# An audio tower (pooling, attention, mixture of experts): filler and shared products moved in the fill and the drain, one expert's split and the last down product reordered

### Which function is being tuned?

```python
def _L0_tok_ref(x, w):            # pairs of frames: softmax over the two, channel by channel
    ...
    scores = jnp.einsum('bnpc,cd->bnpd', window, w)
    weights = jax.nn.softmax(scores, axis=2)
    return jnp.sum(weights * window, axis=2)          # (64, 62, 192)

def _L0_attn_ref(x, w_qkv, b_qkv, w_l, b_l, w_w, b_w, w_proj, b_proj):
    ...
    attn = jnp.einsum('bhnd,bhmd->bhnm', q, k)
    attn = jnp.einsum('bhnm,hg->bgnm', attn, w_l) + b_l[None, :, None, None]
    attn = jax.nn.softmax(attn, axis=-1)
    attn = jnp.einsum('bhnm,hg->bgnm', attn, w_w) + b_w[None, :, None, None]
    out = jnp.einsum('bhnm,bhmd->bnhd', attn, v).reshape(Bq, Nq, Cq)
    return out @ w_proj + b_proj

def _L0_ffn_ref(hidden_states, gate_weight, Wg, Wu, Wd, Ws_g, Ws_u, Ws_d):
    ...
    scores = jax.nn.sigmoid(x @ gate_weight.T)
    capacity = math.ceil(n / E * TOP_K)               # 496 of 3968 tokens, 16 experts
    topk_score, topk_ids = jax.lax.top_k(scores.T, capacity)
    xg = x[topk_ids]
    gate = jax.nn.silu(jnp.einsum('ecd,efd->ecf', xg, Wg))
    up = jnp.einsum('ecd,efd->ecf', xg, Wu)
    out = jnp.einsum('ecf,edf->ecd', gate * up, Wd)
    out = out * topk_score[..., None]
    y = jnp.zeros((n, d), x.dtype).at[topk_ids.reshape(-1)].add(out.reshape(-1, d))
    ...
    shared = jax.nn.silu(hidden_states @ Ws_g.T) * (hidden_states @ Ws_u.T) @ Ws_d.T
    return y + shared

h = _L0_tok_ref(x, L0_tok_w)
h = h + _L0_attn_ref(_layernorm(h), ...)
h = h + _L0_ffn_ref(_layernorm(h), ...)
```

### What was edited?

In the fill, filler products halve in width (256 columns in place of 512, into bank 7 in place of bank 3) and there are more of them: 8 and 8 for 4 and 4 in the first two places, then 4 for 1, and new groups of 3 in steps 0 and 1 and at the end of step 0. In the drain, the first gate product of the shared FFN goes into step 31, to bank 5; the others, and their activations on ScalarE and VectorE, move ahead by up to one step; the gate product of group 1 goes into step 33. The search does 3 rounds in its first group and 4 in the second, and the first group's counts sit one slot later. The copy of `oT` is one instruction in place of two. Expert 1's split is issued ahead of expert 0 on ScalarE, and half of it on VectorE. The last down product begins piece 0 with five chunks and piece 1 with three before it waits for the sixth activation.

```diff
--- before.py
+++ after.py
@@ -55,7 +55,7 @@
 SE = EXPERTS // SETS
 PARTS = LO // GROUP
 SEARCH = 13
-ROUNDS = (4, 3, 3, 3)
+ROUNDS = (3, 4, 3, 3)
 SEARCH_GROUPS = len(ROUNDS)
 FIRST_GROUP = 1
 ROUTE_GROUP, HOT_GROUP, IDS_GROUP = (FIRST_GROUP + SEARCH_GROUPS + n for n in range(3))
@@ -237,10 +237,11 @@
         ps_hT = bank[6][0:HC, 0:KC * TT].rearrange("p (k n) -> p k n", k=KC)
         ps_pool = bank[6][0:TT, 256:256 + C]
         ps_o = bank[7][0:SP_, 0:C]
-        ps_oT = bank[7][0:HC, 0:KC * SP_].rearrange("p (k n) -> p k n", k=KC)
+        ps_oT = bank[7][0:HC, 0:KC * VR].rearrange("p (k n) -> p k n", k=KC)
         ps_r = bank[7][0:TT, 256:256 + C]
 
         ps_g, ps_u, ps_y, ps_x = bank[0:2], bank[2:4], bank[4:6], bank[6:8]
+        ps_g_first = [bank[5]] + ps_g
 
 
         tok_loaded = sem("tok_loaded")
@@ -662,7 +663,8 @@
 
                 act.wait_ge(sh_g_mm, n + 1)
                 count_ge(act, sh_act, n - 1)
-                nc.scalar.activation(silu[b][:], ps_g[b][:, 0:GT], ACT.Silu).then_inc(sh_silu, 1)
+                gate = ps_g_first[0] if n == 0 else ps_g[b]
+                nc.scalar.activation(silu[b][:], gate[:, 0:GT], ACT.Silu).then_inc(sh_silu, 1)
 
             def exponentials_by_head(t, p):
 
@@ -727,10 +729,9 @@
                     t, p = i - 1, (par + 1) % 2
                     act.wait_ge(oT_mm, upto(t, 0))
                     count_ge(act, r_mm, upto(t, -2))
-                    for s in range(SEQS):
-                        ins = nc.scalar.copy(oT[p][0:HC, :, s * WIN:(s + 1) * WIN],
-                                             ps_oT[:, :, s * SECOND:s * SECOND + WIN])
-                    ins.then_inc(oT_ready, 1)
+                    nc.scalar.copy(oT[p][0:HC].rearrange("p k (s m) -> p k s m", s=SEQS),
+                                   ps_oT.rearrange("p k (s m) -> p k s m", s=SEQS)[:, :, :, 0:WIN]
+                                   ).then_inc(oT_ready, 1)
                 if live(i, -2):
                     t, p = i - 2, par
                     act.wait_ge(gate_mm, upto(t, 0))
@@ -749,13 +750,17 @@
                     nc.scalar.activation(row[p][:, C:ROW], tanh_of(t), ACT.Copy, bias=0.5, scale=0.5
                                          ).then_inc(score_ready, 1)
             for i in range(LEAD, LAST):
+                if i == TILES:
+                    shared_silu(0, 0)
+                if i == TILES + 1:
+                    shared_silu(1, 1)
+                    shared_silu(2, 0)
                 step(i, i % 2)
-                if i >= TILES:
-                    shared_silu(i - TILES, (i - TILES) % 2)
+            shared_silu(FC_SH, 1)
             act.wait_ge(score_mm, 1)
             nc.scalar.activation(score[:], ps_score, ACT.Copy, bias=0.5, scale=0.5).then_inc(score_done, 1)
 
-            for n in range(FC_SH * FIRST_GROUP, FC_SH * IDS_GROUP):
+            for n in range(FC_SH * FIRST_GROUP + 1, FC_SH * IDS_GROUP):
                 shared_silu(n, n % 2)
 
             def split_high(e, p, m):
@@ -796,12 +801,12 @@
                     count_ge(act, y_mm, GROUP * (e - 1))
                 nc.scalar.copy(act_hi[p][:, f, :], act_full[f % 2]).then_inc(act_hi_ready, 1)
 
-            def expert(e, p, last=False):
+            def expert(e, p, first=False, last=False):
                 expert_silu(e, 0)
                 expert_silu(e, 1)
                 act_high(e, p, 0)
                 act_high(e, p, 1)
-                if not last:
+                if not first and not last:
                     split_high(e + 1, 1 - p, 0)
                     split_high(e + 1, 1 - p, 1)
                 expert_silu(e, 2)
@@ -818,12 +823,14 @@
 
             act.wait_ge(sh_base, GROUPS)
             x_high(0, 0)
+            split_high(1, 1, 0)
+            split_high(1, 1, 1)
 
             act.wait_ge(sh_base, 2 * GROUPS)
             act.wait_ge(sh_act, FC_SH * GROUPS)
             act.wait_ge(sh_y_mm, 2 * GROUPS)
             split_down(0, 0)
-            expert(0, 0)
+            expert(0, 0, first=True)
             expert(1, 1)
             with by_two(act, 2, EXPERTS - 2) as e:
                 expert(e, 0)
@@ -910,6 +917,8 @@
                     dve.wait_ge(hnT_ready, upto(t, 0))
                     dve.tensor_reduce(hnT[p][0:HC, :, :, WIN], hnT[p][0:HC, :, :, 0:WIN], AX.X,
                                       ALU.add).then_inc(hsum_ready, 1)
+                if i >= TILES and i < TILES + 2:
+                    shared_act(i - TILES, i - TILES, 0, i - TILES)
                 if live(i, 0):
                     dve.wait_ge(s_mm, 2 * upto(i, 0))
                     greatest(par, 1)
@@ -964,8 +973,7 @@
 
             for i in range(LEAD, LAST):
                 step(i, i % 2)
-                if i >= TILES:
-                    shared_act(i - TILES, (i - TILES) % 2, 0, i - TILES)
+            shared_act(2, 0, 0, 2)
 
             dve.wait_ge(score_done, 1)
 
@@ -1044,7 +1052,13 @@
 
             for g in range(SEARCH_GROUPS):
                 def search(k):
-                    if k // 2 < ROUNDS[g]:
+                    if g == 0 and k == 0:
+                        try_steps(0)
+                    if g == 0 and k in (2, 4, 6):
+                        keep_steps(k // 2 - 1)
+                    if g == 0 and k in (3, 5):
+                        try_steps(k // 2)
+                    if g > 0 and k // 2 < ROUNDS[g]:
                         (try_steps, keep_steps)[k % 2](sum(ROUNDS[:g]) + k // 2)
                 shared_group(FIRST_GROUP + g, search)
 
@@ -1145,10 +1159,11 @@
                                       ).then_inc(down_lo_ready, 1)
 
             def x_low(e, p):
-                dve.wait_ge(x_hi_ready, 2 * e + 2)
+                dve.wait_ge(x_hi_ready, 2 * e + 1)
                 count_ge(dve, u_mm, FC_EXP * (e - 1))
                 dve.tensor_tensor(x_lo[p][:], ps_x[0][0:MAIN, 0:CAP], x_hi[p][:].bitcast(F32),
                                   ALU.subtract).then_inc(x_lo_ready, 1)
+                dve.wait_ge(x_hi_ready, 2 * e + 2)
                 dve.tensor_tensor(x_rem[p][REM:2 * REM], ps_x[1][0:REM, 0:CAP], x_rem[p][0:REM].bitcast(F32),
                                   ALU.subtract).then_inc(x_lo_ready, 1)
 
@@ -1170,6 +1185,8 @@
             shared_out(7, 1, 0)
             x_low(0, 0)
             shared_out(7, 1, 1)
+            split_low(1, 1, 0)
+            split_low(1, 1, 1)
             for piece in range(IN_PIECES, IN_PIECES + DOWN_PIECES):
                 split_low(0, 0, piece)
 
@@ -1211,7 +1228,7 @@
 
             def expert(e, p, first=False, last=False):
                 def weights(piece):
-                    if not last:
+                    if not last and not (first and piece < 2):
                         split_low(e + 1, 1 - p, piece)
 
                 def rows_out(j):
@@ -1267,8 +1284,8 @@
             def busy(times):
 
                 for _ in range(times):
-                    nc.tensor.matmul(bank[3].rearrange("p (a n) -> p a n", a=4), ident[:],
-                                     ident[:].unsqueeze(1).to_broadcast([128, 4, 128]), start=True, stop=True)
+                    nc.tensor.matmul(bank[7][:, 0:256].rearrange("p (a n) -> p a n", a=2), ident[:],
+                                     ident[:].unsqueeze(1).to_broadcast([128, 2, 128]), start=True, stop=True)
 
             def mixed_scores(p, b):
 
@@ -1292,7 +1309,7 @@
             def first_shared(f, gate, up):
 
                 if gate:
-                    shared_in(0, f, f % 2, f, wsg_sb, ps_g, sh_g_mm)
+                    shared_in(0, f, f % 2 if f else 0, f, wsg_sb, ps_g if f else ps_g_first, sh_g_mm)
                 if up:
                     shared_in(0, f, f % 2, f, wsu_sb, ps_u, sh_u_mm)
 
@@ -1300,12 +1317,13 @@
                 if i == TILES:
 
                     pe.wait_ge(prob_ready, TILES)
-                    first_shared(0, True, False)
                     pe.wait_ge(probT_ready, TILES)
                     first_shared(0, False, True)
+                    first_shared(1, True, False)
                 if i == TILES + 1:
                     first_shared(1, False, True)
                     first_shared(2, True, False)
+                    shared_in(1, FC_SH, 1, 0, wsg_sb, ps_g, sh_g_mm)
                 if live(i, 0):
                     t, p = i, par
                     pe.wait_ge(q_ready, upto(t, 0))
@@ -1313,6 +1331,8 @@
                     pe.wait_ge(ks1_ready, upto(t, 0))
                     count_ge(pe, prob_ready, upto(t, -1))
                     mixed_scores(p, 0)
+                if i == 0 or i == 1:
+                    busy(3)
                 if live(i, 1):
                     t, p = i + 1, (par + 1) % 2
                     pe.wait_ge(hn_ready, upto(t, 0))
@@ -1322,6 +1342,12 @@
                     ins.then_inc(hnT_mm, 1)
                 if live(i, 0):
                     mixed_scores(par, 1)
+                if i == TILES - 1:
+
+                    pe.wait_ge(v1_ready, TILES)
```

(72 more changed lines are left out.)

### What did one profiled run look like?

The page is one execution under the profiler, slowest core; times in us unless marked ns, Lnnn a source line. Parts: engine busy times, 40 slices in busy tenths (PEclk is TensorE's granted clock), DMA queues, the critical chain, the costliest instruction groups (busy, mean ns, idle before and its releaser), DMA issues.

```text
span 878.3 us, 16054 instructions
## 1 busy us (share of the span) xinstructions
PE 839.2 (96%) x4954; PEld 640.6 (73%) x4954; DVE 648.2 (74%) x1377; ACT 414.4 (47%) x1228; POOL 472.0 (54%) x389
## 2 busy tenths in 40 slices
PE   7899999999999999888999998999999999999993
PEld 3566666666666666555656777898988888888883
DVE  4678888888888888826767537888888787788862
ACT  2456666666666666521111216555555555555530
POOL 3456666666666666600000042576666677677664
PEclk9589999999999999999999999999999999999998
DMA  4521111111111111000010056566665555666532
GB/s 100 133 63 45 49 45 47 47 45 46 48 44 47 45 47 28 11 10 22 19 34 20 18 122 168 125 139 138 139 138 137 135 135 138 148 147 152 97 29 22
DMA packets 70671, 68.59 MB, mean 78 GB/s; under 512 B 34319, under 2 KB 58640, under 8 KB 70609
## 3 DMA queue, kind: packets, MB, share of 16 engines
q1 hardware_dynamic: 29442, 54.82, 22.8%
q0 software_dynamic: 40960, 12.99, 10.7%
q10 hardware_dynamic: 206, 0.01, 0.0%
HBM read 55.08 MB, written 12.44 MB: 77 GB/s over the span
## 4 chain that ended last, share of the span: by engine, by line
PE 85%; issue 6%; DVE 3%; ACT 2%; POOL 2%; DMA 1%; POOLq 0%; DVEq 0%; SPq 0%; ACTq 0%
PE bank L1264 58%; PE bank L1579 8%; PE bank L1382 6%; PE bank L1581 4%; PE bank L1390 2%; PE bank L1533 1%; ACT oT L731 1%; PE bank L1321 1%; PE bank L1270 1%; POOL vs L369 1%; PE bank L1521 1%; PE bank L1398 1%; PE bank L1347 1%; DMA xp_in<-in_xp 1%; DVE ks L858 0%
## 5 line engine op out<-in xcount | busy, mean ns | idle before, releaser
L624 POOL DMA_INDIRECT out_h<-base,idx_s x64 | 142.7, 2230 | 76.7 <-DVE base L1194 47.6
L790 ACT ACTIVATE silu<-bank 128x496 f32<-128x496 f32 x96 | 56.1, 585 | 127.7 <-PE bank L1264 127.0
L1579 PE MATMUL bank<-w_down,act_hi 128*124 128x384 f32 x384 | 109.9, 357 | 2.2 <-DVE act_lo L1209 2.2
L1202 DVE TENSOR_TENSOR act_sh<-silu,bank 128x496 f32<-128x496 f32 x96 | 64.3, 670 | 58.9 <-PE bank L1264 51.0
L1264 PE MATMUL bank<-ks,qT 128*64 128x372 f32 (+3 forms) x512 | 98.2, 504 | 2.9 <-issue 1.8
L1581 PE MATMUL bank<-w_down,act_lo 128*124 128x192 f32 x384 | 96.6, 252 | 0.0
L534 POOL TENSOR_TENSOR ks<-kT,mix_in 64x1488 f32<-64x1488 f32 x32 | 85.3, 2666 | 20.4 <-ACT kT L703 19.8
L605 POOL DMA_INDIRECT xg<-rows_scratch,idx_g x56 | 73.6, 1315 | 29.4 <-issue 27.5
L1264 PE MATMUL bank<-x_hi,w_hi 128*128 128x496 f32 x192 | 75.8, 395 | 3.0 <-DVE act_sh L1202 1.7
L1264 PE MATMUL bank<-x_hi,w_lo 128*128 128x496 f32 x192 | 74.7, 389 | 0.0
L1264 PE MATMUL bank<-x_rem,w_hi 128*128 128x496 f32 x192 | 74.3, 387 | 0.0
(11 more groups left out here) (170 smaller groups left out, 1917.9 us busy)
## 6 DMA issues: line engine op xcount, KB each, us to landing
raw_in<-in_w_main SPq DMA_DIRECT2D x16, 768.0 KB, 5.2
raw_in<-in_w_rem SPq DMA_DIRECT2D x32, 384.0 KB, 7.3
raw_down<-in_wd SPq DMA_DIRECT2D x16, 576.0 KB, 5.0
xT_in<-in_xT SPq DMA_DIRECT2D x32, 186.0 KB, 2.4
xp_in<-in_xp SPq DMA_DIRECT2D x32, 186.0 KB
rows_scratch<-row SPq DMA_DIRECT2D x32, 100.8 KB
out_h<-base SPq DMA_DIRECT2D x8, 372.0 KB
out_h<-base,idx_s POOLq DMA_INDIRECT x64, 7.0
```

The source lines that it names most:

```text
L624: pool.indirect_dma_start(out=out_rows, out_offset=bass.IndirectOffsetOnAxis(ap=idx_s[p][:, j:j + 1].bitcast(U32), axis=0), in_=yo[p][:, j ...
L790: nc.scalar.activation(silu[f % 2][:], ps_g[f % 2][:, 0:CAP], ACT.Silu).then_inc(silu_ready, 1)
L1202: dve.tensor_tensor(act_full[f % 2], silu[f % 2][:], ps_u[f % 2][:, 0:CAP], ALU.mult).then_inc(act_ready, 1)
L1579: nc.tensor.matmul(ps_y[j % 2][0:SLOTS, 0:2 * C], act_hi[p][:, f, slots], w_down[p][:, f].rearrange("p a c -> p (a c)"), start=(f == 0), s ...
```

### How long did it take before?

| | before |
|---|---|
| time, median of 3 (range) | 881.18 us (880.25 to 882.47) |
| profiled execution: its time, its span | 880.75 us, 878.3 us |
| TensorE (PE) busy | 839.2 us, 96% of the span |
| VectorE (DVE), ScalarE (ACT), GpSimd (POOL) busy | 74%, 47%, 54% |
| TensorE waits named from 0 to 60 us | 2.6, 1.8, 1.6 (two), 1.1, 0.5, 0.5 us |
| granted clock, 16 to 20, 20 to 24, 24 to 48, 48 to 50 us | 1.00, 0.66, 0.50, 0.86 |
| granted clock, 368 to 372, 372 to 376, 376 to 380, 396 to 400 us | 1.00, 0.60, 0.97, 0.59 |
| ScalarE at expert 1's split, VectorE at its four pieces | 530.00 us for 2.86 us, 531.52 us for 3.56 us |
| 24 products of `vs` and `probT` at 383.30 us; 4 of `hn2T` and `wsg_sb` at 378.00 us | 2.17 us; 1.83 us |
| longest TensorE wait in expert 0, for `act_sh` | 1.7 us |
| starts of GpSimd's last four scatters | 863.18, 865.71, 868.20, 870.70 us |

### Faster or slower?

Change in run time: -1.4%.

| | before | after |
|---|---|---|
| time, median (range) | 880.71 us (878.5 to 882.47, 4 runs) | 866.56 us (865.46 to 868.39, 4 runs) |
| ratio (95% interval) | 1 | 0.986 (0.9831 to 0.9889) |
| profiled execution: time, span | 880.75 us, 878.3 us | 866.01 us, 864.2 us |

The change makes the kernel 14.2 us faster by the medians. The ratio is an estimate of its own and not their quotient (0.984); by its interval the gain is 9.8 to 14.9 us. The granted clock, averaged over the span, rose from 0.973 to 0.988. To see where the 14.1 us between the two profiled spans lie, cut both traces at the same instructions of TensorE. All are in us: the first two columns are starts, the next two the length of the stretch that ends there, and the last is what the changed kernel gained in it.

The account below looks back on a forecast made before the run. TensorE was taken to bound the kernel almost everywhere, with gains only where it waits or runs at the lower clock. 6.5 + 6.5 + 0 + 1.4 = 14.4 us off 881.2; it took 13.7, to 867.5 us, range 862 to 875.

Parts of the forecast that it names:

- Fill: Steps 0 and 1: filler in TensorE's gaps keeps the clock up; 4 us and 2.5 us gained, 6.5 us in all.
- Drain: After the steady tiles: first gate product fills the wait for row, later products run ahead of their activations; 6.5 us gained.
- Expert 1's split: Expert 0: TensorE waits 1.7 us, but ScalarE may stand at expert 1's weight load before expert 0's first silu; counted 0.
- Tail: Last down product: only the sixth chunk waits, so piece 0 ends 1.4 us sooner and the four scatters follow.
- The strongest way to slower: Filler fails to hold clock, costing 3 us; ScalarE's weight wait costs 3 us; drain only moves waits: 886 us.

### Why was the prediction right, and where its steps were off?

The prediction was 867.5 us (862 to 875); its sum was 14.4 us off the kernel before, of which it took 13.7 without saying why. Measured were 866.56 us, 14.2 us off. The main cause of the gain is that TensorE, which bounds this kernel, waits less and no longer drops to its lower clock for long at both ends of the attention part: 9.1 us in the drain, and most of the 6.9 us ahead of it, by the two traces. With the filler alone the kernel took 871.67 us against 879.34 us; with everything but the filler it took 873.02 us against 879.95 us.

**Fill: forecast 6.5 us, measured 6.9 us up to tile 31, but not by the forecast's terms.** The step said that filler in TensorE's gaps would hold the clock, and that steps 0 and 1 would then be set by VectorE's softmax chain and gain 4 and 2.5 us. The mechanism held. In the changed kernel the granted clock was 1.00 from 16 to 56 us, where it had been 0.50 from 22 to 48 us; TensorE then waited 0.7 us for VectorE's `prob`, and the scores of tile 1 began at 30.46 us, 0.1 us after VectorE had ended the `ks` product that stands behind its softmax. The Trainium skill, "TensorE: Matmul & The Clock Gate", Part 1, says that the clock gate follows how busy the array has been lately; this case's traces agree, as the same products took 1.48 us behind dense filler and 2.75 us behind gaps.

The sizes were other ones. Step 0 gained 2.4 us and step 1 gained 5.9 us, 8.3 us together. Then 2.7 us were lost again in the next two steps: behind a 1.27 us wait for `hn` the changed kernel's clock fell, to 0.61 from 58 to 60 us and 0.53 from 60 to 62 us. Over the 27 tiles behind them 1.1 us were gained, and these are not the filler's. The prediction had put nothing for the `oT` copy, which is one instruction in place of two and the only thing that differs in those steps. From tile 6 to tile 31 the three kernels with two copies took 272.2, 272.3 and 272.2 us, the five with one copy 271.2, 270.5, 270.7, 270.6 and 270.9 us, so that this copy is worth 1.0 to 1.7 us. What the filler is worth is seen at tile 6: three executions with the old filler were there at 85.4, 83.6 and 84.4 us, four with the new one at 79.6, 77.5, 81.0 and 78.1 us, which is 5.5 us between the means. In the second of the old ones the clock fell only at about 29 us, and in the third of the new ones it was 0.50 from 32 to 36 us.

**Drain: forecast 6.5 us, measured 9.1 us.** The mechanism was right, the size too small. The first gate product, moved into the 2.50 us wait for `row`, was worth 3.5 us by itself, and what it did was more than the step said. In the kernel before the clock fell twice in the drain, to 0.50 at 374 us and at 398 us; with this one product moved it stayed at 1.00 to the end of the drain. So the 24 products behind the wait for `row` took 2.17 us in place of 3.29 us and the six transposes 0.87 us in place of 1.37 us. And behind the 1.70 us wait for `act_sh`, which was still there, the product took 1.93 us in place of 3.33 us, which the prediction had put down to the later products. A new 0.76 us wait for `row` stood against it. What else was moved was worth 5.6 us.

In the whole drain, waits of 6.0 us went (1.86 us of the first one for `row`, 0.50 us of a later one, 0.37 and 1.70 us for `act_sh`, 1.59 us for the first count), the full clock gave 3.5 us (1.12, 0.50, 1.50 and 0.33 us), and new waits took 0.45 and 0.26 us: 8.8 us, and 0.3 us are not placed. The prediction had listed 7.7 us of this and taken 1.2 us off for new waits. It left out 1.7 us of transposes and small waits, and only 0.7 us of new waits came. Here the products that were pulled ahead of the serial chain filled the waits, and the waits went and did not only move.

**Expert 1's split: forecast 0, and from the histogram to the last x product 1.8 us were lost.** Of them 0.6 us lie ahead of expert 0's first x product and 1.2 us behind it. The step named the right danger, that ScalarE would stand at the load of expert 1's weights ahead of expert 0's first silu, and gave it no cost. It stood there for 2.83 us, and the first silu came 7.2 us after `x_rem` in place of 3.2 us with the split put back. TensorE then waited 1.92 us inside expert 0, for its third chunk, in place of 1.73 us for its fifth, and its clock was 0.66 from 515 to 520 us, behind that wait. The wait hangs on when a transfer lands, and it varied: in two other executions with the early split it was 4.3 and 6.8 us, and TensorE's wait 4.56 and 7.14 us; in a third TensorE waited 2.46 us. From expert 0's first x product to the last of expert 15, four executions with the early split took 333.9, 332.7, 336.8 and 339.5 us, four with the late one 332.7, 332.7, 333.1 and 332.5 us: 2.9 us between the means, most of it from two executions. The times do not confirm a loss of that size: the kernel with the split put back had a ratio of 0.9856, the changed one 0.986, and their intervals are 0.006 wide. What is shown is the wait, and no gain is to be seen from the early split; how much it costs on average stays open. The Trainium skill, "TensorE: Matmul & The Clock Gate", in the specification table at its head, says that ScalarE's queue is strictly first in, first out; the trace agrees, as the silu, whose five products had ended at about 510.2 us, ran at 513.25 us behind the split and the `w_down` copy.

Ahead of the experts TensorE waited 3.27 us for the gather of expert 0's rows, where it had not waited in the kernel before, and the twelve products behind ran at a lower clock (3.76 us for 2.12 us). The prediction did not have this, but the change is not shown to be its cause. With the filler alone, where the code at this place is that of the kernel before, TensorE waited 2.05 us there, with the one gate product alone 2.99 us, and in the changed kernel with the split put back 0.19 us. Two things varied from one execution to the next. The 24 down products ahead took 4.14 us in five of the eight traces, and 6.79, 6.85 and 5.62 us in the others, where the clock fell behind no wait; in the two slowest TensorE came late enough to wait for nothing. And from the gather's first issue to the transposes, where TensorE did wait, it was 12.4 to 15.5 us. One edit that was not run alone may have helped here: VectorE now takes the first low part of expert 0's rows before ScalarE's second high part is ready, and TensorE's gap ahead of the first x product was 0.2 us in three traces with it, and 0.68 us in two without it.

**Tail: forecast 1.4 us, measured -0.1 us.** This is the step that failed. It said that piece 0 would end 1.4 us sooner, since only its sixth chunk still waits, and that the scatters would follow. Two things were overlooked. VectorE computes the fifth chunk's low part behind the sixth's activation, so TensorE could begin only 0.7 us sooner (1.84 us after the last x product began, in place of 2.56 us). Then three chunks of piece 1, 0.86 us, stood ahead of piece 0's sixth, whose activation was ready by then. 0.72 us won and 0.86 us lost is the -0.1 us seen. TensorE's first product of the last down product in the changed kernel, and the first scatter:

```profile
844.33 0.41 PE L1623 MATMUL bank<-w_down,act_hi 128*124 128x384 f32 x1 [1.45 <-issue]
849.11 2.22 POOL L625 DMA_INDIRECT out_h<-base,idx_s  x1 [3.53 <-DVE base L1211]
```

VectorE's timeline shows why TensorE could not begin sooner:

```profile
842.98 0.67 DVE L1219 TENSOR_TENSOR act_sh<-silu,bank 128x496 f32<-128x496 f32 x1 [1.01 <-PE bank L1281]
843.57 1.43 DVE L1226 TENSOR_TENSOR act_lo<-act_sh,act_hi 128x496 fp32r<-128x496 f32 x2
```

The low parts of chunks 5 and 6 are one pair behind the sixth activation, and TensorE began behind the first of the two. In a run in which piece 0 is finished ahead of piece 1 the first scatter came 5.76 us after the last x product began, against 6.62 us: the 0.86 us are the order of the chunks.

That the total came out so close is luck in part: 2.6 us too little in the drain and 0.4 us up to tile 31 stood against 1.8 us lost from the histogram to the last x product and 1.5 us missing in the tail, and the 0.4 us are themselves a sum of larger misses.

The strongest way to slower was that the filler would not hold the clock, that the split would cost 3 us and that the drain would only move its waits. The first and the last did not come. The split's wait did, and in two of four executions with the early split TensorE waited more than 3 us for it (4.56 and 7.14 us).

### What carries over to other kernels?

Price a wait on TensorE with what it does to the clock behind it, and look at the whole stretch that follows: here one product of 1.83 us, moved into a wait of 2.50 us, gave 3.5 us, since two falls of the clock went with it. Look at the stretches that a change is not aimed at, too: 0.06 us in each steady tile, from one copy in place of two, came to more than 1 us. Cut both traces at the same instructions and take the differences stretch by stretch, since a total that fits can hide one term that is too small and another that never came. Before an instruction is put earlier in an in-order queue, ask when its transfer lands, and before a product is begun in parts, look at which part the next engine waits for.

### What did the runs show of the hardware?

With the same filler the clock did not fall at the same time in each execution: with the old one at about 21, 29 and 20 us, and in the last of them it was back at 1.00 at 31 us and fell again at 34 us. With the larger groups ahead of step 0 but without the groups of three it fell at 31 us; with all of the filler it stayed up in three executions to 56 us, and fell at 31 us in a fourth.

The same wait did not have the same effect each time. Behind the 1.70 us wait for `act_sh` the product took 3.33 us in the kernel before (clock 0.59 from 396 to 400 us), and 1.93 us in two others with the same wait. In the two executions with the old drain the clock fell twice in it, at different places; in the six with the first gate product in the wait for `row` it did not fall at all.

The clock also fell without a wait: at 24 down products ahead of the experts it was 0.50 in three of eight executions, with TensorE busy all the time before, and 1.00 in the other five. Kernels of this kind also spread more than their medians suggest: the one with the old filler and the new drain ran from 865.48 to 875.14 us in seven executions.
